# The order in which VectorE turns the halves of a chunk, in a graph layer of 8192 nodes

## What was changed

VectorE's order of turns, for the chunks before SPLIT, becomes all four quarters of half 0 and then all four of half 1. SPLIT becomes the number of the last chunk but one, so that chunk 29 is loaded by rows and turned in TURN_ORDER, as those before it; chunk 30 is still loaded by columns and turned in SPLIT_ORDER.

```diff
-    SPLIT = LC - 2
+    SPLIT = LC - 1
...
-        TURN_ORDER = ((0, 0), (1, 0), (2, 0), (0, 1), (3, 0), (1, 1), (2, 1), (3, 1))
+        TURN_ORDER = ((0, 0), (1, 0), (2, 0), (3, 0), (0, 1), (1, 1), (2, 1), (3, 1))
```

## The program it belongs to

```python
keep = (u >= 0.1).astype(x.dtype)
x_drop = x * keep / (1.0 - 0.1)
y = x + jnp.matmul(adj, x_drop)            # adj 8192 x 8192, x 8192 x 64, float32
m = jnp.mean(y, axis=-1, keepdims=True)
v = jnp.var(y, axis=-1, keepdims=True)
out = (y - m) / jnp.sqrt(v + 1e-5)
```

## Baseline

| | before |
|---|---|
| time, median of 3 | 683.77 us |
| profiled execution: time | 683.07 us |
| its span | 681.0 us |
| VectorE busy | 608.3 us (89%) |
| TensorE busy (matmul) | 540.5 us (79%) |
| ScalarE busy | 412.5 us (61%) |
| loads, in nearly every slice of the span | 421 to 423 GB/s |
| chain that ended last | 67% DMA `adj_in<-adj`, 16% VectorE turns |
| mean granted TensorE clock | 0.894 |

### Its profile

The page is one execution under the profiler, slowest core; times in us unless marked ns, Lnnn a source line. Parts: engine busy times, 40 slices in busy tenths (PEclk is TensorE's granted clock), DMA queues, the critical chain, the costliest instruction groups (busy, mean ns, idle before and its releaser), DMA issues.

```text
span 681.0 us, 36257 instructions
## 1 busy us (share of the span) xinstructions
PE 540.5 (79%) x17024; PEld 430.5 (63%) x17024; DVE 608.3 (89%) x436; ACT 412.5 (61%) x671; POOL 149.6 (22%) x175
## 2 busy tenths in 40 slices
PE   6457779896779988796897877799687889779884
PEld 4345667675567765575676755677465677568773
DVE  7688888999889999899898998899988899889995
ACT  0707765675774655768556577567478566567860
POOL 2301111121411133112411114112141113111221
PEclk9868998798899877798988878989788998789998
DMA  8999999999999999999999999999999999999990
GB/s 249 416 421 423 421 421 423 422 421 422 423 422 421 421 423 423 421 422 422 421 423 422 423 421 421 423 422 413 416 422 422 422 422 421 423 384 413 400 359 22
DMA packets 49702, 274.98 MB, mean 404 GB/s; under 512 B 1616, under 2 KB 12368, under 8 KB 19984
## 3 DMA queue, kind: packets, MB, share of 16 engines
q1 hardware_dynamic: 48848, 272.77, 97.7%
q0 software_dynamic: 560, 1.84, 0.7%
q10 hardware_dynamic: 272, 0.13, 0.1%
HBM read 272.63 MB, written 2.10 MB: 403 GB/s over the span
## 4 chain that ended last, share of the span: by engine, by line
DMA 67%; DVE 16%; issue 10%; PE 3%; SPq 2%; DVEq 0%; POOLq 0%; POOL 0%; ACT 0%; ACTq 0%
DMA adj_in<-adj 67%; DVE adj_t L266 16%; PE acc L356 3%; SPq L160 1%; SPq L161 1%; DVEq L260 0%; DVE stats L286 0%; POOLq L65 0%; DVE h L279 0%; PE agg L380 0%; POOL rstd L453 0%; DVE mean_var L291 0%; SPq L186 0%; ACT sums L244 0%; DVE h L346 0%
## 5 line engine op out<-in xcount | busy, mean ns | idle before, releaser
L356 PE MATMUL acc<-adj_t,x_rep 32*64 32x256 f32 x16896 | 525.5, 407 | 133.1 <-DVE adj_t L266 120.6
L266 DVE STREAM_TRANSPOSE adj_t<-adj_in 128x2048 f32<-128x2048 f32 x248 | 550.3, 2283 | 61.0 <-DMA adj_in<-adj 46.8
L356 PEld LDWEIGHTS acc<-adj_t,x_rep 32*64 32x64 f32 x16896 | 415.6, 143 | 239.8 <-issue 154.9
L218 ACT ACTIVATE x_rep<-x_next 32x512 f32<-32x512 f32 (+1 forms) x640 | 402.1, 628 | 229.8 <-PE acc L356 220.3
L447 POOL COPY x_rep<-x_next 128x512 f32<-128x512 f32 x64 | 39.4, 615 | 332.9 <-PE acc L356 332.9
L439 POOL TENSOR_TENSOR x_next<-keep,x_sb 128x512 f32<-128x512 fp8e4 x64 | 70.8, 1107 | 170.5 <-ACT x_rep L218 152.3
L453 POOL TENSOR_TENSOR rstd<-var_eps,neg_half 128x4 f32<-128x4 f32 x16 | 16.3, 1026 | 21.1 <-DVE var_eps L296 21.1
L275 DVE STREAM_TRANSPOSE adj_t<-adj_in 128x2048 f32<-128x2048 f32 (+1 forms) x10 | 17.9, 1854 | 0.7 <-DMA adj_in<-adj 0.7
L319 DVE MEMSET adj_t<- 128x4096 f32 x4 | 13.9, 3472 | 4.2 <-issue 4.2
L380 PEld LDWEIGHTS agg<-fold,sums 128*128 128x128 f32 x128 | 14.9, 191 | 4.0 <-issue 2.7
L380 PE MATMUL agg<-fold,sums 128*128 128x64 f32 x128 | 16.0, 278 | 0.9 <-ACT sums L244 0.9
(11 more groups left out here) (12 smaller groups left out, 6.4 us busy)
## 6 DMA issues: line engine op xcount, KB each, us to landing
adj_in<-adj SPq DMA_DIRECT2D x58, 4096.0 KB, 16.8
adj_in<-adj SPq DMA_DIRECT2D x8, 2048.0 KB, 15.6
adj_in<-adj SPq DMA_DIRECT2D x6, 1024.0 KB, 14.9
adj_in<-u SPq DMA_DIRECT2D x8, 256.0 KB, 4.3
x_sb<-x SPq DMA_DIRECT2D x8, 256.0 KB, 5.4
adj_in<-adj SPq DMA_DIRECT2D x4, 512.0 KB, 11.0
out<-h POOLq DMA_DIRECT2D x7, 256.0 KB, 7.0
out<-h ACTq DMA_DIRECT2D x1, 128.0 KB, 1.9
```

Of the source, the lines that this page charges most:

```text
L218: last = nc.scalar.activation(to, at, COPY)
L266: nc.vector.transpose(dst[:, i], src).then_inc(turned[q], 1)
L356: return nc.tensor.matmul(acc[r][half * D:(half + 1) * D, 0:COLS], x_rep[part, step, (kq - r) % Q, col:col + D], moving[part], start=start ...
```

## Expected

Loads bound the kernel before at 19.87 us a chunk; after, a serial loop of TensorE and two VectorE turns, 22.4 us. Taking 2.35 us over 29 chunks, 68 us, 683.8 + 68 = 752 us, range 727 to 770.

## Measured

Run time went up by 6.8%.

The kernel after took 730.73 us (median of 4 runs, 729.46 to 731.35) against 684.13 us of the kernel before in the same comparison: a ratio of 1.068 (95% interval 1.066 to 1.070), 46.6 us slower. The execution that was profiled took 731.35 us, with a span of 729.2 us.

The account below looks back on a forecast made before the run.

Parts of the forecast that it names:

- What bound the kernel before: Steady stretch before: loads bind, one chunk every 19.87 us; VectorE's turn (0,1) waits for them, 8.1 us against 2.7 for TensorE.
- The order closes a ring: Chunks 1 to 29: TensorE's four quarters, turns (3,0) and (0,1), then TensorE's start follow serially, 21.94 us before the fold.
- The size of a chunk in the ring: Each chunk after: 16.77 us TensorE, 4.57 us two turns, 0.60 us to first matmul, plus fold: 22.4 us.
- turns and start: Between TensorE's passes: turns (3,0) and (0,1) at 2.28 us each, then 0.60 us to the first matmul.
- the fold: In every fourth chunk, inside the serial loop of the two engines: 2.0 us, or 0.5 us a chunk.
- a small allowance for the clock: Some chunks may do a little better on the clock, so 2.35 us a chunk was taken as the loss.
- The pace before: Steady stretch of the kernel before: one chunk follows another every 19.87 us.
- The clock: TensorE, idle 5.2 us a chunk instead of about 4 us, should keep its half clock after each idle time.
- Residual, statistics and the end: Residual and statistics fall into VectorE's wait; the last two chunks keep their order; no time was added.
- The turn order within chunk 29: In chunk 29, the changed order of turns was called a trifle, with no size given.
- The way to no change: Clock stays full, TensorE's part about 14.3 us, loop 20.0 us, loads bind again: 686 us; within 0.5% had chance 0.05.

## Looking back

### Why the prediction was right in its mechanism and 21 us too high

The kernel took 730.7 us, where 752 us were predicted, and lies near the low end of the range of 727 to 770 us. The main cause of the measured 46.6 us is a ring between two engines that the new order closes. Quarter 3 of `adj_t` has one buffer. VectorE's turn (3,0), which writes it, waits until TensorE has used that quarter of the chunk before, and TensorE's next start waits for turn (0,1). With (3,0) ahead of (0,1), each chunk takes TensorE's four quarters plus these two turns, one after the other, whatever the loads do. The number that shows it: with three turns between instead of two, and the same work in all, the kernel took 805.4 us, and TensorE waited 2.2 us longer before each of 29 chunks, one turn. With half of the bytes of most loads left out the kernel after still took 730.0 us, while the kernel before fell from 684.1 to 631.9 us.

**What bound the kernel before.** The prediction said the loads, from the waits of VectorE in front of (0,1). Right: with half of the bytes of most loads left out it was 52.3 us faster.

**The order closes a ring, and the loads stop binding.** The prediction said that TensorE's four quarters and the turns (3,0) and (0,1) would then follow one another in each of the chunks 1 to 29. Right. VectorE's idle time before its turns went from 46.8 us for the loads to 95.3 us for TensorE, and the chain that ended last from 67% loads to 3%. The new order with the column slots left as they were took 726.6 us, so 42.7 us are the order's; with the column slots moved alone the old order took 683.9 us, no change. The Trainium skill (Perfetto Trace Analysis, Optimization Strategy) says that one and the same gap repeated over a stretch on the engine that should be saturated can come from too few buffers for the next tile. By that rule, the trace agrees: TensorE's gap is 5.25 to 5.31 us before each of the chunks 1 to 29, and the buffer in question is the single one of quarter 3. No run gave that quarter a second buffer.

**The size of a chunk in the ring.** This is the step that missed. The prediction had 16.77 us of TensorE, of which 16.58 us busy and 0.19 us until VectorE goes on, 5.17 us of turns and start, and 0.5 us of the fold (the small matmuls that add up a group's sums): 22.44 us. It took 22.2 us after a small allowance for the clock. Measured over the starts of 28 chunks: 21.70 us. TensorE's products took 16.04 us a chunk in place of 16.58, the gap before them 5.26 us in place of 0.19 + 5.17 = 5.36, and the fold 6 x 1.93 / 28 = 0.41 us in place of 0.5. So most of the error is TensorE's part, which was read from one chunk, and that chunk was a slow one: the page before has 525.5 us in 33 passes, 15.92 us each, and the page after 530.1 us, 16.06 us each. The 0.5 us between 22.2 and 21.70 make 28 x 0.5 = 15 us of the 21 us.

**The pace before.** The prediction took 19.87 us from the same chunk for what was 20.08 us on average over 28 chunks: 28 x 0.21 = 6 us more of the miss. Both errors went the same way.

**The clock.** The prediction said that TensorE would still begin each chunk at half clock, as it idles before it. It did in the chunks looked at: two of them, from the kernel after, with the window in which the clock rose (its granted share is the third number from the end).

```profile
281.58 15.41 PE L356 MATMUL acc<-adj_t,x_rep 32*64 32x256 f32 x512 [5.26 <-DVE adj_t L266]
283.00:284.50 1.50, 1.50 (x41) 0.54 0.97 404
326.61 16.77 PE L356 MATMUL acc<-adj_t,x_rep 32*64 32x256 f32 x512 [5.25 <-DVE adj_t L266]
331.00:332.50 1.50, 1.50 (x48) 0.62 1.03 437
```

A share of 0.54 over 1.5 us is 1.4 us at half clock and the rest at full. So the clock rose 2.8 us after the start in the first and 5.5 us after it in the second, which took 1.4 us longer. The mean granted clock was 0.880 after and 0.894 before, and the products 530.1 us and 525.5 us. The Trainium skill (TensorE: Matmul & The Clock Gate, What's actually happening) tells of two states only, 1.2 GHz after idle time and 2.4 GHz after sustained work, and of a point of change that shifts with where the first matmul falls. By that rule the trace agrees: passes of the same products, between gaps of the same 5.3 us, took 15.4 to 16.8 us.

**Residual, statistics and the end.** VectorE's work on the residual and the statistics was said to fall into its wait. Right where looked at: in the kernel after, the residual's 0.7 us is followed by 2.58 us of waiting for TensorE, so it costs nothing:

```profile
231.10 0.74 DVE L279 SCALAR_TENSOR_TENSOR h<-agg,x_sb 128x256 f32<-128x256 f32 x2
234.42 6.70 DVE L266 STREAM_TRANSPOSE adj_t<-adj_in 128x2048 f32<-128x2048 f32 x3 [2.58 <-PE acc L356]
```

The turn order within chunk 29 was called a trifle. It is about 4 us, the difference between 730.7 us and the 726.6 us with the column slots left as they were, since it puts this chunk into the ring too. Against the kernel before, all from the start of chunk 28 on cost 2.3 us, close to the 2.35 us that the sum had counted for one chunk.

**The way to no change.** The prediction held that at full clock TensorE's part would take 14.3 us, the ring would be about as short as the loads' pace, and the loads would bind again at about 686 us. The clock did not stay full, 0.880, so no run shows that time. Its 14.3 us is borne out: the pass of chunk 29 in the kernel before, with 0.32 us of idle time ahead of it and a granted clock of 1.00, took 14.07 us, and 0.19 us until VectorE goes on make 14.26. With that pass, the gap of 5.26 us and the 0.41 us of the fold the ring would be 19.7 us, by estimate, under the 20.08 us of the loads. The ring was shortened another way, by leaving out 12 of the 16 blocks of products in TensorE's fourth quarter. That took 695.4 us, with 58.8 us of VectorE's waits on TensorE and 2.0 us on the loads, at a clock of 0.835. What bound there in most chunks was the ring of quarter 2, three quarters of TensorE and three turns, 19.87 us in the shortest chunk; the mean over four chunks was 20.48 us. The prediction had not counted this second ring.

### What to carry to other kernels

In a producer's order of work, look, for each single-buffered tile, at the path from "its consumer is done" to "the consumer can start the next round": everything that stands between in the producer's order is serial with the consumer's whole pass. A turn that must wait belongs behind the one that lets the consumer start, even if the other order frees a load slot sooner. And price such a loop with the mean over the span, not with one pass, and back-to-back instructions by the time from one start to the next, not by their duration: 17 turns of 2.29 us took 37.49 us in a row, 2.21 us each.

### What the runs showed of the hardware that was not expected

- Identical passes of 512 products between equal gaps of 5.3 us took 15.4 to 16.8 us; the clock rose 2.8 us after the start in one of 15.41 us, and 5.5 us after it in one of 16.77 us. With gaps of 7.5 us (three turns in the ring) the products took 537.1 us in all at a mean clock of 0.826; with the loads halved in the old order and 106.5 us of idle time before them in all, they took 501.0 us at 0.94.
- Halving the load traffic left VectorE's turn as it was, 2290 and 2290 ns in the new order, 2283 and 2285 ns in the old one.
- The kernel before took 20.08 us a chunk, though 8.39 MB at 422 GB/s make 19.9 us. The stores of the results, 2.10 MB in all and so 0.07 MB a chunk, would take 0.16 us of the same engines, by estimate; this was not isolated.
